# Block copies issued by two queues, VectorE's last-head work moved, and masked logarithms kept in DRAM after the first head

**Profiler page.** One profiled execution on the slowest core, in us unless ns is written; L12 is line 12 of the kernel. 1 busy time (PEld: TensorE's weight loads), 2 busy tenths in 40 slices (PEclk: granted clock), 3 DMA queues, 4 the chain that ended last, 5 costly groups with the idle time before them and its releaser, 6 DMA issues. The chain is left out here.

```text
span 1069.1 us, 15320 instructions
## 1 busy us (share of the span) xinstructions
PE 1028.3 (96%) x5177; PEld 831.9 (78%) x5177; DVE 609.4 (57%) x976; ACT 318.5 (30%) x495; POOL 44.8 (4%) x120
## 2 busy tenths in 40 slices
PE   7899999999999999999999999999999999989895
PEld 5677777787878888788788878878888787878674
DVE  5698876533145666512566662246666414677776
ACT  4434355421322222332222223222222332213312
POOL 1100100000000000000000000000000000500000
PEclk9999999999999999999999999999999999999898
DMA  8676553211113333301333340123333201432234
GB/s 295 203 251 195 160 191 117 82 50 40 40 49 111 83 92 95 98 0 55 103 91 95 97 99 22 39 88 97 97 94 88 61 0 48 144 97 76 69 87 131
DMA packets 53165, 105.06 MB, mean 98 GB/s; under 512 B 5711, under 2 KB 36681, under 8 KB 49798
## 3 DMA queue, kind: packets, MB, share of 16 engines
q1 hardware_dynamic: 51142, 93.63, 29.9%
q0 software_dynamic: 1696, 9.90, 2.6%
q10 hardware_dynamic: 288, 1.05, 0.3%
HBM read 60.97 MB, written 17.38 MB: 73 GB/s over the span
## 5 line engine op out<-in xcount | busy, mean ns | idle before, releaser
L73 PE MATMUL wps<-g_hi,pt_hi 128*128 128x512 f32 (+1 forms) x400 | 159.4, 399 | 18.3 <-DVE pt_lo L1155 18.3
L75 PE MATMUL sps<-hT_hi,qt_lo 128*128 128x512 f32 (+1 forms) x480 | 170.4, 355 | 0.0
L74 PE MATMUL sps<-hT_lo,qt_hi 128*128 128x512 f32 (+1 forms) x480 | 170.4, 355 | 0.0
L73 PE MATMUL sps<-hT_hi,qt_hi 128*128 128x512 f32 (+1 forms) x480 | 169.9, 354 | 0.0
L74 PE MATMUL wps<-g_lo,pt_hi 128*128 128x512 f32 (+1 forms) x400 | 157.7, 394 | 0.0
L75 PE MATMUL wps<-g_hi,pt_lo 128*128 128x512 f32 (+1 forms) x400 | 157.2, 393 | 0.0
L1030 ACT CAST pt_hi<-by_col 128x512 fp32r<-128x512 f32 (+1 forms) x120 | 59.2, 547 | 245.2 <-DMA by_col<-blocks 238.0
L1155 DVE TENSOR_TENSOR pt_lo<-by_col,pt_hi 128x512 fp32r<-128x512 f32 (+1 forms) x120 | 67.9, 616 | 110.7 <-ACT pt_hi L1030 109.8
L1139 DVE STREAM_TRANSPOSE blocks<-probs 128x1280 f32<-128x1280 f32 x40 | 98.6, 2465 | 33.1 <-ACT probs L1018 30.0
L73 PEld LDWEIGHTS wps<-g_hi,pt_hi 128*128 128x128 f32 (+1 forms) x400 | 76.2, 191 | 36.0 <-DVE pt_lo L1155 21.1
L73 PEld LDWEIGHTS sps<-hT_hi,qt_hi 128*128 128x128 f32 x480 | 90.7, 189 | 16.3
(11 more groups left out here) (224 smaller groups left out, 1520.3 us busy)
## 6 DMA issues: line engine op xcount, KB each, us to landing
by_col<-blocks SPq DMA_DIRECT2D x160, 160.0 KB, 3.1
logs_in<-log_counts SPq DMA_DIRECT2D x40, 625.0 KB, 3.8
log_counts<-log_round SPq DMA_DIRECT2D x40, 157.0 KB, 2.9
raw<-in_Wv SPq DMA_DIRECT2D x4, 1024.0 KB, 6.0
raw<-in_Ws SPq DMA_DIRECT2D x4, 1024.0 KB, 6.2
M_all<-m_out SPq DMA_DIRECT2D x16, 256.0 KB, 3.7
A_all<-o_a SPq DMA_DIRECT2D x16, 256.0 KB, 4.7
a_raw<-A_all POOLq DMA_DIRECT2D x4, 1024.0 KB, 5.1
```

What stands on the lines that cost most here:

```text
L73: nc.tensor.matmul(out, l_hi, r_hi, start=start, stop=False, skip_group_check=True)
L74: nc.tensor.matmul(out, l_hi, r_lo, start=False, stop=False, skip_group_check=True)
L75: return nc.tensor.matmul(out, l_lo, r_hi, start=False, stop=stop, skip_group_check=True)
```

**Old kernel.**

- median of 3 runs: 1073.74 us (1072.88 to 1073.99)
- profiled execution, its own time: 1070.87 us
- its span: 1069.1 us
- TensorE busy: 1028.3 us (96%)
- VectorE busy: 609.4 us (57%)
- ScalarE busy: 318.5 us (30%)
- GpSimd busy: 44.8 us (4%)
- mean granted clock of TensorE: 0.991

**Task.**

```python
def _L0_gnn_ref(x, edge_index, Wq, bq, Wk, bk, Wv, bv, Wskip, bskip, Wlin, blin, gamma, beta):
    src, dst = (edge_index[0], edge_index[1])
    q = (x @ Wq + bq).reshape(n, H, OUT_DIM)
    k = (x @ Wk + bk).reshape(n, H, OUT_DIM)
    v = (x @ Wv + bv).reshape(n, H, OUT_DIM)
    alpha = jnp.einsum('ehc,ehc->eh', q[dst], k[src]) / np.sqrt(OUT_DIM)
    amax = jax.ops.segment_max(alpha, dst, num_segments=n)
    ex = jnp.exp(alpha - amax[dst])
    denom = jax.ops.segment_sum(ex, dst, num_segments=n)
    attn = ex / denom[dst]
    msg = attn[:, :, None] * v[src]
    agg = jax.ops.segment_sum(msg, dst, num_segments=n).reshape(n, HC)
    x_attn = agg + x @ Wskip + bskip
    x_lin = x_attn @ Wlin + blin
    h = x_lin + x_attn[:, :OUT_DIM]
    mu = jnp.mean(h, axis=-1, keepdims=True)
    var = jnp.mean((h - mu) ** 2, axis=-1, keepdims=True)
    return gamma * (h - mu) / jnp.sqrt(var + 1e-05) + beta
h = jnp.maximum(_layernorm(x, axis=-1), 0.0)
x = x + _L0_gnn_ref(h, edge_index, ...)
```

**Modification.**

- The four block copies of a tile are issued by two queues, two by SyncE and two by ScalarE, which waits for the transpose and the earlier split as SyncE does.
- The masking of the logarithms is made only in the first head; SyncE stores the masked tile over the unmasked one in DRAM, and waits for the store before it loads the next tile. VectorE's first head is unrolled.
- v is added to all ten tiles at the start of the last head.
- Tiles 0 to 5 are normalized by ScalarE (scale and bias), and multiplied by gamma and added to x + beta by GpSimd; tiles 6 to 9 stay on VectorE.
- In a head's start, the low part of g's seventh piece is taken before the first tile's share, and the last head's splits are in a slightly other order.

```diff
@@ -46,7 +46,7 @@
 assert all((n * BLK_MUL) >> BLK_SHIFT == n // SB for n in range(N)) and N * BLK_MUL < 1 << 24
 CONSTS = 8
 
-HT_AT = 111040
+HT_AT = 111104
 
 WARM = 14
 SCALE = float(D) ** -0.5
@@ -793,6 +793,7 @@
         mv = sb("mv2", [P, NT, 2], F32)
         std = sb("std2", [P, NT], F32)
         rstd = sb("rstd2", [P, NT], F32)
+        nmr = sb("nmr2", [P, NT], F32)
         x = keep["x_late"]
         h_r = [turned["h_hi"], turned["h_lo"]]
 
@@ -800,7 +801,7 @@
         wps = [ctx.enter_context(nc.psum_tensor(f"wps{b}", [P, 512], F32)) for b in range(2)]
 
         m_in, a_in, logs_in, row_in, x_in = sem("m_in"), sem("a_in"), sem("logs_arrived"), sem("row_in2"), sem("x_in2")
-        logs_used = sem("logs_used")
+        logs_used, logs_back = sem("logs_used"), sem("logs_back")
         w_done = [sem(f"w_done{b}") for b in range(2)]
         w_free = [sem(f"w_free{b}") for b in range(2)]
         q_done, qt_hi, qt_lo, g_hi, g_lo = sem("q_done"), sem("qt_hi_done"), sem("qt_lo_done"), sem("g_hi_done"), sem("g_lo_done")
@@ -818,6 +819,7 @@
         st_done, yb_done = sem("st_done"), sem("yb_done")
         var_done, std_done, scale_done = sem("var_done"), sem("std_done2"), sem("scale_done")
         zg_done, xb_done, out_ready, out_stored = sem("zg_done"), sem("xb_done"), sem("out_ready"), sem("out_stored")
+        normed, gamma_done, soon_ready = sem("normed"), sem("gamma_done"), sem("soon_ready")
 
 
 
@@ -826,6 +828,8 @@
 
         BATCHES = [(0, 4), (4, 6), (6, 8), (8, 9), (9, NT)]
 
+        SOON = 6
+
         def use(h, i):
 
             return START + W * h + i // 2
@@ -836,6 +840,12 @@
         def done(h, i):
 
             return START + W_DONE * h + i // 2 + 1
+
+        def send_blocks(engine, a, quarters):
+            for k in quarters:
+                engine.dma_start(by_col[a][:, k, :, :].rearrange("p s c -> p (s c)"),
+                                 blocks[32 * k:32 * k + 32, :, :, :].rearrange("a j s c -> a j (s c)")
+                                 ).then_inc(col_in[a], 16)
 
         def sync(sp):
 
@@ -851,12 +861,20 @@
                 sp.wait_ge(t_done, n + 2)
 
                 sp.wait_ge(pt_lo, 3 * n + 3)
-                for k in range(4):
-                    sp.dma_start(by_col[a][:, k, :, :].rearrange("p s c -> p (s c)"),
-                                 blocks[32 * k:32 * k + 32, :, :, :].rearrange("a j s c -> a j (s c)")
-                                 ).then_inc(col_in[a], 16)
-
-            with sp.Fori(0, H) as h:
+                send_blocks(sp, a, (0, 1))
+
+            for t in range(NT):
+                if t > 0:
+
+                    sp.wait_ge(logs_back, 16 * t)
+                load_logs(t, t)
+                if t > 0:
+                    to_columns(t - 1, (t - 1) % 2)
+                sp.wait_ge(masked, t + 1)
+                sp.dma_start(dram["L"][t * P:(t + 1) * P, 0:N], logs[:, :]).then_inc(logs_back, 16)
+            to_columns(NT - 1, (NT - 1) % 2)
+            sp.wait_ge(logs_back, 16 * NT)
+            with sp.Fori(1, H) as h:
                 load_logs(0, NT * h)
                 with sp.Fori(0, NT // 2 - 1) as u:
                     n = NT * h + 2 * u
@@ -870,7 +888,10 @@
                 to_columns(n + 1, 1)
 
             for t in range(NT):
-                sp.wait_ge(out_ready, t + 1)
+                if t < SOON:
+                    sp.wait_ge(soon_ready, t + 1)
+                else:
+                    sp.wait_ge(out_ready, t - SOON + 1)
                 p = rows_of(t)
                 sp.dma_start(io["out"][t * P:t * P + p, :], y[0:p, t, :]).then_inc(out_stored, 16)
             sp.wait_ge(out_stored, 16 * NT)
@@ -901,6 +922,12 @@
             for t in range(NT):
                 p = rows_of(t)
                 nc.gpsimd.tensor_tensor(x[0:p, t, :], x[0:p, t, :], beta[0:p, :], ALU.add).then_inc(xb_done, 1)
+            pool.wait_ge(xb_done, NT)
+            for t in range(SOON):
+                pool.wait_ge(normed, t + 1)
+                nc.gpsimd.tensor_tensor(y[:, t, :], y[:, t, :], gamma[:, :], ALU.mult).then_inc(gamma_done, 1)
+                pool.wait_ge(gamma_done, t + 1)
+                nc.gpsimd.tensor_tensor(y[:, t, :], y[:, t, :], x[:, t, :], ALU.add).then_inc(soon_ready, 1)
 
         def tensor(pe):
             def scores(n, a):
@@ -1023,6 +1050,11 @@
                 act.wait_ge(w_done[i % 2], done(h, i))
                 nc.scalar.copy(g_r[0][:, s, :], wps[i % 2][:, :]).then_inc(g_hi, 1)
 
+            def to_columns(n, a):
+                act.wait_ge(t_done, n + 2)
+                act.wait_ge(pt_lo, 3 * n + 3)
+                send_blocks(act, a, (2, 3))
+
             def take_pt(n, v, a):
                 act.wait_ge(col_in[a], 64 * v + 64)
                 for g, (start, end) in enumerate(TG):
@@ -1060,7 +1092,9 @@
                 act.wait_ge(s_done, n + 1)
                 q_hi(2, n + 2, 0)
                 softmax(n, 0)
-                for s in range(NT // 2, NT):
+                take_g(h, NT // 2)
+                to_columns(n, 0)
+                for s in range(NT // 2 + 1, NT):
                     take_g(h, s)
                 take_pt(n, NT // 2 * h, 0)
                 step(1, n + 1, NT // 2 * h, 1)
@@ -1069,18 +1103,26 @@
                 act.wait_ge(s_done, n + 1)
                 q_hi(t + 2, n + 2, a)
                 softmax(n, a)
+                to_columns(n, a)
                 take_pt(n, v, a)
 
             def end_head(h):
                 n, v = NT * h + NT - 2, NT // 2 * h + NT // 2 - 1
                 softmax(n, 0)
+                to_columns(n, 0)
                 softmax(n + 1, 1)
                 take_pt(n, v, 0)
+                to_columns(n + 1, 1)
 
             def batch_std(b):
                 start, end = BATCHES[b]
                 act.wait_ge(var_done, b + 1)
                 nc.scalar.activation(std[:, start:end], std[:, start:end], ACT.Sqrt).then_inc(std_done, 1)
+
+            def normalize(t):
+                act.wait_ge(scale_done, 1 if t < BATCHES[0][1] else 2)
+                nc.scalar.activation(y[:, t, :], y[:, t, :], ACT.Identity, bias=nmr[:, t:t + 1], scale=rstd[:, t:t + 1]
+                                     ).then_inc(normed, 1)
 
             with act.Fori(0, H - 1) as h:
                 start_head(h)
@@ -1100,6 +1142,8 @@
                 if t == 7:
                     batch_std(1)
                 step(t, NT * h + t, (NT * h + t) // 2, t % 2)
+                for k in {5: (0, 1), 6: (2, 3), 7: (4, 5)}.get(t, ()):
+                    normalize(k)
             end_head(h)
             batch_std(2)
             take_pt(NT * H - 1, NT // 2 * H - 1, 1)
@@ -1115,14 +1159,16 @@
             def mask(n):
 
                 dve.wait_ge(logs_in, 16 * n + 16)
-                nc.vector.scalar_tensor_tensor(out=logs[:, :], in0=logs[:, :], scalar=NONE_SCALE, in1=logs[:, :],
-                                               op0=ALU.mult, op1=ALU.min).then_inc(masked, 1)
+                if isinstance(n, int) and n < NT:
+
+                    nc.vector.scalar_tensor_tensor(out=logs[:, :], in0=logs[:, :], scalar=NONE_SCALE, in1=logs[:, :],
+                                                   op0=ALU.mult, op1=ALU.min).then_inc(masked, 1)
+                    dve.wait_ge(masked, n + 1)
 
             def row_max(n, a):
 
                 dve.wait_ge(share_done, n + 1)
                 dve.wait_ge(s_done, n + 1)
-                dve.wait_ge(masked, n + 1)
                 dve.sem_inc(row_turn, 1)
                 nc.vector.tensor_tensor_reduce(sps[a][:, 0:N], sps[a][:, 0:N], logs[:, :], 1.0, -BIG / 2, ALU.add,
                                                ALU.max, mx[:, :]).then_inc(mx_done, 1)
@@ -1237,9 +1283,10 @@
                 q_lo(2, n + 2, 0)
                 split_g(h, NT // 2)
                 turn_blocks(n)
+                split_g(h, NT // 2 + 1)
                 take_share(0, n, 0)
                 mask(n + 1)
-                for s in range(NT // 2 + 1, NT):
+                for s in range(NT // 2 + 2, NT):
                     split_g(h, s)
                 split_pt(n, 0)
 
@@ -1248,7 +1295,6 @@
                 yt = y[:, bass.ds(t, 1), :].rearrange("p a d -> p (a d)")
                 nc.vector.scalar_tensor_tensor(out=yt, in0=keep["v_row"][:, :], scalar=has[:, bass.ds(t, 1)], in1=yt,
                                                op0=ALU.mult, op1=ALU.add).then_inc(yb_done, 1)
-                dve.wait_ge(yb_done, t + 1)
 
             def tile_stats(t):
 
@@ -1272,12 +1318,17 @@
             def batch_scale(b):
                 start, end = BATCHES[b]
                 dve.wait_ge(std_done, b + 1)
-                nc.vector.reciprocal(rstd[:, start:end], std[:, start:end]).then_inc(scale_done, 1)
+                last = nc.vector.reciprocal(rstd[:, start:end], std[:, start:end])
+                if start < SOON:
+                    step(last)
```

(51 more changed lines are left out.)

**Outcome.** Run time stayed within half a per cent, down by 0.29%.

The kernel after the change takes 1069.95 us (median of 11 runs, 1067.87 to 1074.84) against 1073.51 us before (median of 11, 1071.76 to 1075.35). The ratio is 0.9971, with an interval of 0.9958 to 0.9983: faster, by 0.3% in place of the 1.8% forecast. The two profiled executions have the same span, 1069.1 us, so what their stages gain and lose sums to nothing and shows where each microsecond went.

What follows compares the result with a forecast made beforehand. TensorE, busy 96% of the span, was taken to bound the kernel; about 13 us of late waits, 2 to 3 of earlier ones and about 4 of clock made 19.5 us off 1073.7: 1054 us, range 1047 to 1063.

Steps and rivals of the forecast that it cites:

- The last head's waits go: Last head, beyond 900 us: of TensorE's 14.2 us of waits for the split, about 13 us go.
- the clock's return: Past 1000 us: of the granted clock's 7.2 us shortfall, about 4 us come back, since TensorE no longer pauses.
- The finishing: Last head: VectorE adds v and finishes two tiles behind each split, five operations of 0.75 us, before the next row maximum.
- Two queues shorten the chain by an estimated 1 us: Chain from row maximum to split: issuing the four block copies from two queues shortens it by an estimated 1 us.
- The rival: Every tile: ScalarE, waiting for the transpose and issuing copies, brings pt_hi 1 us late, about 1094 us; chance of slower 0.06.
- Storing the masked logarithms fits in a tile's 14 us: Store of the masked logarithms: it fits in a tile's 14 us; no cost was put in the sum.
- Of the 6.7 us before, 2 to 3 go: Three earlier heads: TensorE's waits of 4.1 us for the split and 2.6 us for g_lo shrink by 2 to 3 us.
- The mask that is dropped from 30 tiles: VectorE: the mask of 1.44 us is dropped from 30 of 40 tiles, with no separate gain in the sum.
- The drain: Kernel's end, behind the last product: it stays; no gain was forecast.

**Why the prediction was wrong.**

**The measured outcome.** The change makes the kernel 0.3% faster, 1073.5 to 1070.0 us, because two of its parts take back nearly all that the others give. With the work of the last head moved and VectorE's start of a head reordered (and VectorE's first head unrolled), the kernel takes 1048.9 us against 1072.6 us: 24 us less, of which the reordering is 8. Issuing half of the block copies from ScalarE takes 11.9 us of that back (1060.8 us). Masking the logarithms once and storing them takes another 9 us (1070 us), because the store runs beside those copies: with the same store held until the copies have landed, masking once is a gain, 1056.1 us. ScalarE's share of the copies is the main cause: with all copies issued by SyncE the whole rest of the change takes 1050.2 us.

**The last head's waits go: right, and near in size.** The prediction put at 13 us what would go of TensorE's 14.2 us of waits for the split beyond 900 us, and at 4 us the clock's return, 17 us together. The wait fell by 10.9 us, to 3.3 us. The granted clock from 1000 to 1030 us rose from 0.89 to 1.00, and TensorE was busy 200.1 us in the last head in place of 204.2 us. The head took 14.6 us less in all, 225.8 to 211.2 us. The finishing did stand ahead of the row maximum, but not behind each split as the prediction had it: only in three tiles, whose distance to the next maximum was 17.3 to 17.5 us and fell to 13.6, 13.6 and 14.3 us. Three tiles with no finishing behind them had 14.3 to 14.9 us before and 13.5 to 14.9 us after. The distance from the second maximum to the third was 17.6 us and stayed long, 16.3 us, with the additions of v gone from it.

**"Two queues shorten the chain by an estimated 1 us": wrong, and the step that failed first.** In a tile of the second head the columns were there 7.2 us after the transpose began, against 7.7 us before, so half a microsecond was won on a chain that TensorE, busy for the tile's whole 13.6 us, did not wait for. The price, for which the sum had no term, lay elsewhere. ScalarE works through its own instructions in order, so a copy that it issues behind a wait holds up all that follows. At the start of a head that is the seventh piece of g, taken 5.7 us after the sixth in place of 2.0 us (second head, two queues against one, no store in either). Its PSUM bank (one of the banks that TensorE writes its results to) is late, TensorE idles 2.3 us, and the next row maximum comes 22.6 us or more after the first, 25.0 us at worst, not 20.8 us. With only the first tile's copies given back to SyncE the kernel took 1057.2 us, 13 us less than after the change. The Trainium skill ("DMA: Bandwidth & Descriptors", "Issuing engines are not separate DMA queues") says that issuing from several engines saves only the sequencer's time; that agrees with the 0.5 us won.

**The rival: right engine, wrong place.** The prediction's way to a slower kernel had ScalarE's wait for the transpose bring the high part of the split late in every tile, 1 us in 40 tiles. In the second and third head it came late only in the first tile and in the last one (9.1 to 9.8 us after the transpose began, against 8.0 to 8.2 us). The first is the one that costs: with its copies issued by SyncE and the last tile's left as they were, these heads took 192.8 and 192.0 us, against 193.4 and 191.8 us with all copies by SyncE.

**"Storing the masked logarithms fits in a tile's 14 us": wrong by what it was measured against.** There is room in the tile, but the store was issued 1.7 us after the first block copies, while they were in flight (337.98 us against 336.3 us in one tile), and 1.0 us after ScalarE began to issue its second one. That copy then landed 6.0 us after its issue, against 4.1 us in the same tile with the store held; the other three changed by about 0.2 us or less. The split, the next row maximum and the next tile followed late: 15.1 us per tile in place of 13.8 us before, from the second row maximum to the ninth. With the same store held until the copies had landed the kernel took 1056.1 us and the first head's extra time was gone, 204.4 us in place of 216.5 us. With one queue, in which the store is issued behind all four copies, the first head took 4.5 us more than without a store. The Trainium skill ("DMA: Bandwidth & Descriptors", "Queues, rings and completion order") has each DMA engine take turns between the issuing engines' rings; the trace agrees in that the late copy is one on ScalarE's ring, while those that stand ahead of the store on SyncE's ring hardly changed (a median of 3.2 against 3.1 us).

**"Of the 6.7 us before, 2 to 3 go": wrong in sign.** The 6.7 us were read from 380 us on, and the first head begins at 248 us: in the three earlier heads these waits were 8.1 us, and they became 20.3 us. Yet VectorE's new order at the head's start was there to remove the part on g_lo (the low part of a piece of g, whose taking frees the PSUM bank), and the sum did not price it: alone it is worth 7.8 us (1056.7 to 1048.9 us with everything else equal), more than the 5.1 us of idle time that the old order shows for g_lo in four heads. In the one trace of each the remainder is TensorE busy 2.6 us longer, 1.9 us of it in the second head, where the granted clock fell once with the old order (0.83 from 630 to 640 us) and not with the new one.

**The mask that is dropped from 30 tiles** had no term of its own in the sum. VectorE lost 47 us of work in all. With two queues and the store held back, masking once took 1056.1 us against 1060.8 us for masks in every head, 4.7 us less; with one queue and the store not held the two measured the same (1050.2 and 1048.9 us), since the store cost the first head what the masks gave. One place where it shows is a head's end, where the mask stood between the last two row maxima: 8.1 us apart with it, 6.9 us without. All copies by SyncE together with a held store was not run.

**The drain** (what is left after the last product) **stayed**, as said: from the last addition to `y` to the end 6.1 us (1062.98 to 1069.1 us) in both.

**What to carry to other kernels.**

A transfer moved to a compute engine's queue brings its waits with it: look at what that engine does next in every stage, not at the average tile, and keep the issue on an idle engine where a wait precedes it. A new transfer that "fits" must be placed by what is in flight when it starts; a wait for the urgent transfer's landing can cost nothing and give back more than 10 us, as it did here. And where a bound engine shows short waits at each start of a loop, one instruction of another engine taken ahead of a longer one may be worth more than the waits add up to (here 7.8 against 5.1 us).

**What the runs showed of the hardware.**

- Two 160 KB block copies take ScalarE 1.69 to 1.77 us to issue (1.10 us of it for the second) and SyncE 1.20 us.
- A 625 KB store issued 1.0 us after a block copy on another engine's queue let that copy land after 6.0 us in place of 4.1 us. The store itself took 5.3 us (median from 350 to 448 us), against 3.0 us when it ran behind the copies.
- After the 2.3 us of idle time at the second head's start the granted clock averaged 0.94 over 30 us (510 to 540 us, the kernel after the change). With a pause of the same length at the same place, in the kernel with two queues and no store, it stayed at 1.00.
